# One-hot rows by group, projections over more banks, and a new queue order in the front of a fused attention and expert kernel

**Profile.** One profiled execution on the slowest core, in us unless ns is written; L12 is line 12 of the kernel. 1 busy time (PEld: TensorE's weight loads), 2 busy tenths in 40 slices (PEclk: granted clock), 3 DMA queues, 4 the chain that ended last, 5 costly groups with the idle time before them and its releaser, 6 DMA issues.

```text
span 1155.4 us, 23388 instructions
## 1 busy us (share of the span) xinstructions
PE 1100.5 (95%) x7090; PEld 896.3 (78%) x7090; DVE 927.0 (80%) x1872; ACT 883.7 (76%) x1574; POOL 334.1 (29%) x348
## 2 busy tenths in 40 slices
PE   7999888689999999999999999999998999999998
PEld 5787666579999999999999999999974555555555
DVE  7569999578878878887888788878866777887877
ACT  5674766677777777777777777777769999999997
POOL 3000001233333333333333333332305888710000
PEclk9999999899999999999999999999999999999999
DMA  7831114697888888878888988898859999921401
GB/s 293 280 122 38 37 37 128 232 378 271 290 303 299 269 309 295 292 271 313 298 290 279 307 297 280 293 300 305 273 190 234 158 156 146 146 55 46 138 1 37
DMA packets 97408, 250.92 MB, mean 217 GB/s; under 512 B 11600, under 2 KB 32208, under 8 KB 96976
## 3 DMA queue, kind: packets, MB, share of 16 engines
q1 hardware_dynamic: 77904, 195.77, 49.8%
q0 software_dynamic: 19456, 54.54, 19.2%
HBM read 190.96 MB, written 59.31 MB: 217 GB/s over the span
## 4 chain that ended last, share of the span: by engine, by line
PE 73%; DVE 12%; ACT 7%; DMA 3%; issue 3%; SPq 1%; ACTq 0%; DVEq 0%
PE psum L835 59%; PE psum L963 5%; PE psum L1048 4%; ACT ph L803 3%; PE psum L976 2%; ACT pf L801 2%; DVE reg_c L1152 2%; DVE mraw L1133 2%; DMA sraw<-wshared 2%; DVE mix_r L1142 1%; DMA k_dram<-bits 1%; DVE reg_b L1255 1%; PE psum L874 1%; DVE reg_b L1254 1%; DMA reg_b<-x 1%
## 5 line engine op out<-in xcount | busy, mean ns | idle before, releaser
L1297 DVE TENSOR_TENSOR ew_r<-eraw,ew_r 128x1024 fp32r<-128x1024 f32 (+1 forms) x256 | 245.1, 958 | 80.1 <-ACT ew_r L696 69.2
L835 PE MATMUL psum<-ew_r,xT_r 128*128 128x256 f32 x1536 | 215.9, 290 | 8.2 <-issue 8.2
L517 POOL COPY idx_now<-table 128x1 uint32 (+1 forms) x128 | 73.6, 575 | 502.9 <-DVE chosen L1318 336.5
L835 PE MATMUL psum<-ph,v_r 128*65 128x512 f32 (+3 forms) x640 | 217.7, 389 | 0.5
L696 ACT ACTIVATE ew_r<-eraw 128x1024 fp32r<-128x1024 f32 (+1 forms) x256 | 215.7, 843 | 2.8 <-issue 2.8
L1411 DVE TENSOR_TENSOR pl<-pf,ph 128x1024 fp32r<-128x1024 f32 (+1 forms) x160 | 176.3, 1118 | 51.3 <-ACT ph L803 48.4
L835 PE MATMUL psum<-sw_r,xst_r 128*128 128x256 f32 x1536 | 216.6, 291 | 0.6
L835 PEld LDWEIGHTS psum<-ew_r,xT_r 128*128 128x128 f32 x1536 | 192.2, 191 | 20.0 <-issue 8.4
L835 PEld LDWEIGHTS psum<-sw_r,xst_r 128*128 128x128 f32 x1536 | 193.2, 192 | 2.0 <-DVE sw_r L1302 2.0
L801 ACT ACTIVATE pf<-psum 128x1024 f32<-128x1024 f32 (+1 forms) x160 | 154.3, 979 | 13.4 <-PE psum L1048 12.7
L725 ACT ACTIVATE h_r<-psum 128x128 fp32r<-128x128 f32 x256 | 71.1, 278 | 121.3 <-PE psum L976 121.3
(11 more groups left out here) (166 smaller groups left out, 1618.3 us busy)
## 6 DMA issues: line engine op xcount, KB each, us to landing
eraw<-wexperts SPq DMA_DIRECT2D x128, 768.0 KB, 7.0
y_dram<-ysb SPq DMA_DIRECT2D x128, 256.0 KB, 5.4
sraw<-wshared SPq DMA_DIRECT2D x8, 768.0 KB, 8.2
v_dram<-vals SPq DMA_DIRECT2D x4, 1040.0 KB, 5.2
vraw<-v_dram SPq DMA_DIRECT2D x8, 520.0 KB, 7.7
reg_b<-x SPq DMA_DIRECT2D x4, 1024.0 KB, 9.2
xn_dram<-reg_b SPq DMA_DIRECT2D x4, 1024.0 KB, 4.8
xT_dram<-xnT SPq DMA_DIRECT2D x16, 256.0 KB, 4.3
```

Source lines behind the costliest of these rows:

```text
L517: own.step(pool.tensor_copy(idx_now[:, r:r + 1], table[:, bass.ds(s, 1)]))
L835: mm = pe.matmul(dst, lhs[a], rhs[b], start=first and n == 0, stop=last and n == 2)
L1297: dve.tensor_tensor(ew_r[f % 2][:, 1, cols], eraw[:, f % 4, cols], as_f32(ew_r[f % 2][:, 0, cols]), ALU.subtract).then_inc(done, 1)
```

**Starting point.**

| what | value |
|---|---|
| time, median of 3 | 1156.36 us (1153.14 to 1156.81) |
| profiled execution, its time | 1157.14 us |
| its span | 1155.4 us |
| TensorE matmuls, busy | 1100.5 us (95%) |
| VectorE, busy | 927.0 us (80%) |
| ScalarE, busy | 883.7 us (76%) |
| first expert matmul of slot 0 starts | 221.79 us |

**Task.**

```python
xn = layernorm(x)
xx = shift(xn) - xn                           # the token before, minus this one
xq, xk, xv = [(xn + xx * x_m) @ W_m.T for m in (q, k, v)]
qb, kb = schmitt_bits(xq), schmitt_bits(xk)   # a scan along time, then +-1
attn = softmax(causal(qb @ kb.T)) @ sigmoid(xv)
att_out = emb1 * attn + emb0 * (1 - attn)
dom = softmax(gelu(mean(xn) @ te_W1.T + b1) @ te_W2.T + b2) @ affinity.T
logits = xn @ Wr.T + 0.5 * dom
idx = top_k(logits + router_bias, 4)          # weights: softmax, renormalised over the four
ffn_out = sum_e combine[:, e] * (silu(xn @ Wg[e]) * (xn @ Wu[e])) @ Wd[e] + shared(xn)
out = x + att_out + ffn_out
```

**Modification.** The one-hot rows of a chunk are written by two comparisons on all 16 columns at once; the place and slot numbers are first copied in pairs to 16 bit, and the factor of the token number becomes four ScalarE passes per chunk. From the seventh projection group on, units go over six and at last eight banks, by a table. Bits have three buffers instead of two. The two last weight matrices are loaded earlier. The orders in all queues are written out anew. The buffers of the first slots lie where the front's memory is free early: the first shared part, the first expert's halves and the first token transposes are placed among the last groups, and three units of the last group come behind slot 0's transposes.

```diff
+        row_pairs = reg_b[:, 6784:6912].bitcast(F16).rearrange("p (h j n) -> p h j n", h=2, n=2)
...
+        BANKS = [(0, 1, 2, 3)] * 6 + [(4, 5, 0, 1), (2, 3, 4, 5), (0, 1, 2, 3), (4, 5, 0, 1), (2, 3, 0, 1), (4, 5, 7, 6)]
+        def bank_of(u):
+            return BANKS[u // DC][u % DC]
...
             # SyncE
+            load_weights(MATRICES[1])
             sp.dma_start(te1_sb, te1).then_inc(te_in, 16)
...
-            load_weights(MATRICES[1])
-            sp.wait_ge(w_low[MATRICES[0]], 1)
-            load_weights(MATRICES[2])
+                if g == 0:
+                    sp.wait_ge(w_low[MATRICES[0]], 1)
+                    load_weights(MATRICES[2])
...
-            for s in range(4):
-                load_expert(s, s)
-            store_bits(1, 0)
             sp.wait_ge(weight_out, 16)
             sp.wait_ge(xT_out, 16 * NT)
+            load_expert(0, 0)
             sp.dma_start(xtile[:, :, :], xT_dram[0]).then_inc(xtile_in, 16)
             load_shared(0)
-            for c in range(1, NCH):
-                store_bits(1, c)
+            for s in range(1, 4):
+                load_expert(s, s)
+            store_bits(0, NCH - 1)
+            store_bits(1, 0)
+            sp.wait_ge(mix_low, NG)
             load_shared(1)
...
             # ScalarE
+            def by_token(i):
+                act.wait_ge(placed, i + 1)
+                for t in range(TPC):
+                    mine = slot_h[i % 2][:, t * K:(t + 1) * K, :]
+                    ins = act.activation(mine, mine, ACT.Copy, scale=token[:, i * TPC + t:i * TPC + t + 1])
+                ins.then_inc(listed, 1)
...
-            for g in range(NCH, NG - 1):
-                both_bounds(g)
-                input_high(g + 2)
-                own_share(g + 3)
...
-                signs(g)
+            both_bounds(5, [0])
+            own_share(8)
+            signs(4)
+            both_bounds(5, [1])
+            input_high(7)
+            by_token(0)
+            both_bounds(5, [2, 3])
+            by_token(1)
...
+            act.wait_ge(proj_ps, 2 * NCH * DC)
+            shared_high(0)
+            both_bounds(8, [2, 3])
+            both_bounds(9, [0])
+            input_high(11)
...
             # TensorE
-            pe.wait_ge(qk_read, (NCH * 2 - 1) * DC + 1)
+            pe.wait_ge(qk_read, held_bank((NG - 1) * DC + 1) - NCH * DC + 1)
+            pe.wait_ge(qk_read, (NG - NCH - 1) * DC - 1)
             transpose_tokens(0, 0)
-            pe.wait_ge(qk_read, NCH * 2 * DC)
+            project(11, [1, 2, 3])
+            pe.wait_ge(qk_read, (NG - NCH - 1) * DC)
...
             # VectorE
             def places(i):
                 dve.wait_ge(onehot_ok, 1)
                 at_least(dve, list_ps, i - 1)
-                for j in range(TPC * K):
-                    t, k = i * TPC + j // K, j % K
-                    dve.tensor_scalar(place_h[i % 2][:, j, :], iota_h[:, :], lof[:, t, k:k + 1], None, ALU.is_equal)
-                    ins = dve.tensor_scalar(slot_h[i % 2][:, j, :], iota_h[:, :], hif[:, t, k:k + 1], token[:, t:t + 1], ALU.is_equal, ALU.mult)
-                ins.then_inc(listed, 1)
+                mine = slice(i * TPC * K, (i + 1) * TPC * K)
+                columns = iota_h[:, :].rearrange("p (a n) -> p a n", n=2).unsqueeze(1).to_broadcast([P, TPC * K, P // 2, 2])
+                for h, onehot in enumerate((place_h[i % 2], slot_h[i % 2])):
+                    ins = dve.tensor_tensor(onehot.rearrange("p j (a n) -> p j a n", n=2), columns,
+                                            row_pairs[:, h, mine].unsqueeze(2).to_broadcast([P, TPC * K, P // 2, 2]), ALU.is_equal)
+                ins.then_inc(placed, 1)
...
-            expert_low(0, 0, UP, eup_exp, eup_low)
-            expert_low(0, 0, DOWN, edn_high, edn_low)
-            tile_low(0)
-            shared_low(0)
-            scans(NG - 1)
-            tokens_low(0, 0)
+            shared_low(0)
+            input_low(11)
+            scans(9)
+            expert_low(0, 0, DOWN, edn_high, edn_low)
+            tile_low(0)
+            scans(10)
+            expert_low(0, 0, UP, eup_exp, eup_low)
+            tokens_low(0, 0)
             routing_share(0, 0)
+            scans(11)
```

More of the change, by code:

```diff
@@ L186, in build @@
                 w_r.append(sb("w_r2", [P, 2, DC, D], F32R, first))
-            bits = [sb(f"bits{b}", [P, DC, CH], BF16, front) for b in range(2)]
+            tail = sb("tail", [P, 1024], phase=front)
+            bits = [sb(f"bits{b}", [P, DC, CH], BF16, front) for b in range(NBITS)]
         xs = reg_b[:, :].rearrange("p (t d) -> p t d", t=NT)
@@ L280, in build @@
         bits_ok, v_out = sem("bits_ok"), sem("v_out")
-        bits_out = [sem("bits_out0"), sem("bits_out1")]
+        bits_out = [sem(f"bits_out{b}") for b in range(NBITS)]
         xT_out, xtile_in, gt_ps = sem("xT_out"), sem("xtile_in"), sem("gt_ps")
@@ L315, in later, with held_bank, bits_stored @@
             return n % NP, n >= NP
+        BANKS = [(0, 1, 2, 3)] * 6 + [(4, 5, 0, 1), (2, 3, 4, 5), (0, 1, 2, 3), (4, 5, 0, 1), (2, 3, 0, 1), (4, 5, 7, 6)]
+        def bank_of(u):
+            return BANKS[u // DC][u % DC]
+        def held_bank(u):
+            return max([v for v in range(u) if bank_of(v) == bank_of(u)], default=None)
+        def bits_stored(b):
+            return 16 * len(range(b, 2 * NCH, NBITS))
         SUMS, BACK, ADD = 3, 3, 6
@@ L424, in step @@
                     sp.wait_ge(edn_low, s + 1)
+                    if isinstance(s, int) and s == 0:
+                        sp.wait_ge(eup_low, 1)
                     load_expert(s + 4, f % 4)
@@ L434, in step @@
                     sp.wait_ge(eup_low, SLOTS)
-                    for b in range(2):
-                        sp.wait_ge(bits_out[b], 16 * NCH)
+                    for b in range(NBITS):
+                        sp.wait_ge(bits_out[b], bits_stored(b))
                     sp.wait_ge(v_out, 16 * NCH)
@@ L603, in input_high, with both_bounds @@
                 act.activation(mix_r[g % 2][:, 0], mraw[g % 2][:, :, :], ACT.Copy).then_inc(mix_high, 1)
-            def both_bounds(g):
-                for n in range(DC):
+            def both_bounds(g, parts=range(DC)):
+                for n in parts:
                     j, u = (g - NCH) * DC + n, g * DC + n
@@ L620, in signs, with values @@
                 act.wait_ge(scanned, (i + 1) * DC)
[L621 to L626, removed]
+                at_least(act, bits_out[i % NBITS], 16 * (i // NBITS))
+                act.activation(bits[i % NBITS][:, :, :], state, ACT.Sign, bias=below[:, :]).then_inc(bits_ok, 1)
+            def values(c, parts=range(TPC)):
+                for t in parts:
                     u = c * DC + t
@@ L641, in token_sums, with logits_out, task_hidden, task_exp @@
                 ins.then_inc(sums_ok, 1)
+            def by_token(i):
[4 more added lines that the diff above has]
+                ins.then_inc(listed, 1)
+            def logits_out():
+                act.wait_ge(lg_ps, 1)
+                act.wait_ge(xn_out, 16 * NCH)
+                act.activation(lg, psum[:, 4:6, :].rearrange("p b (t e) -> p (b t) e", e=E), ACT.Copy).then_inc(lg_read, 1)
+            def task_hidden():
+                act.wait_ge(h1_ps, 1)
+                for j in range(2):
+                    g = act.activation(h1[:, j:j + 1], psum[:, 6, j:j + 1], ACT.Gelu, bias=cols_sb[:, COL_B1 + j:COL_B1 + j + 1],
+                                       scale=1.0 / N)
+                g.then_inc(h1_ok, 1)
+            def task_exp():
+                act.wait_ge(z_ok, 1)
+                act.activation(td[:, 4:8], td[:, 0:4], ACT.Exp, bias=td[:, 8:9], accum_out=td[:, 9:10]).then_inc(z_exp, 1)
+            def routing_exp():
+                act.wait_ge(lg_shift, 1)
+                act.activation(ex, ex, ACT.Exp).then_inc(lg_exp, 1)
             def transposed_group(c):
@@ L676, in _ @@
-            act.activation(td[:, 4:8], td[:, 0:4], ACT.Exp, bias=td[:, 8:9], accum_out=td[:, 9:10]).then_inc(z_exp, 1)
-            weights_high(MATRICES[2])
-            values(2)
+            values(1, [1])
+            own_share(4)
+            values(1, [2])
+            input_high(3)
+            values(1, [3])
+            task_hidden()
+            own_share(5)
+            task_exp()
+            values(2, [0])
+            logits_out()
+            values(2, [1])
             input_high(4)
-            own_share(5)
@@ new lines, in _ @@
+            both_bounds(4, [0])
+            own_share(7)
+            both_bounds(4, [1])
+            input_high(6)
+            both_bounds(4, [2, 3])
+            both_bounds(5, [0])
[6 more added lines that the diff above has]
+            by_token(1)
+            both_bounds(6, [0])
+            own_share(9)
+            both_bounds(6, [1])
+            by_token(2)
+            both_bounds(6, [2])
@@ L693, in expert_high @@
+            signs(5)
+            input_high(8)
+            both_bounds(6, [3])
+            by_token(3)
```

(235 more changed lines are left out.)

136 lines of the change are left out of this document (62 added, 74 removed).

**Estimate beforehand.** TensorE bounds the kernel nearly everywhere, but a full VectorE sets the pace between projection groups. Recoverable: 13.9 + 10.4 = 24.3 us at most; three quarters, about 18 us, gave 1138 us, range 1128 to 1150.

**Outcome.** The edit saved 2.6% of the run time.

The kernel now takes 1126.95 us (median of 4 runs, 1125.23 to 1127.34) against 1156.59 us: a ratio of 0.9737, 95% interval 0.9716 to 0.9758, or 29.6 us less. The span of the profiled execution fell from 1155.4 to 1124.8 us.

A forecast was written before the change was run, and what follows sets the result against it.

The forecast's parts named there:

- 128 small comparisons: VectorE in the projections: removing them frees 35.8 us (19.8 + 16.0); with the eight replacements, VectorE gets 18 to 27 us back.
- the wait for the bounds: Between 60 and 262 us TensorE loses 13.9 us to bounds ScalarE has not copied out, which wait for VectorE's scans.
- the 9 us that the forecast had as its lower bound: Eight group-wide comparisons on VectorE: at most about 18 us, half of that if 16-bit operands run faster.
- the hand-over: From the projections to the first slots: TensorE loses 10.4 us; more banks and an earlier shared unit and last group address it.
- The discount of a quarter: Of at most 24.3 us recoverable on the path, three quarters taken, about 18 us, since queues stay in fixed order.
- The forecast's way to a slower kernel: 12 us of new ScalarE work blocks bounds and signs, first slots await the second shared load: about 1162 us; slower 0.06.

**Why the prediction was too careful.**

The forecast was 1138 us, between 1128 and 1150, and the kernel took 1126.95.

- **What bounds the front: right, with one wait missing.** The forecast said that TensorE starves between projection groups because VectorE is full, and that 128 small comparisons of 35.8 us are what to take out. It named the wait for the bounds, which ScalarE copies out of the banks. About 1 us inside that wait stood another, for the low part of the next input, which VectorE writes: with more banks alone in the old kernel the gaps stayed, up to 3.67 us, and the group of one of them started 0.1 us after that low part was written. Eight group-wide comparisons on 16-bit operands measured 9.4 us, 1.21 us each, near the 9 us that the forecast had as its lower bound; a subtraction of as many 32-bit elements took 2.28 us. The Trainium skill ("VectorE: DVE Perf Modes", "What auto-detection actually checks") says that an operation on two tensors handles two elements at a time if every tensor is 16-bit with step 1; the trace agrees, with 1.21 against 2.28 us, though no run here writes the comparison in 32 bits. The token factor on ScalarE measured 10.3 us (some 12 forecast), and TensorE had no gap beside it.
- **The main cause is VectorE's load.** With the group-wide comparisons alone in the old kernel, old order and old banks, the time fell from 1155.3 to 1141.9 us, and TensorE's gaps from 13.9 to 3.6 us. With the small comparisons put back into the new kernel the time rose by 18.1 us to 1145.1. More banks alone, under a full VectorE, gave 1154.3 against 1156.6 us, a ratio of 0.9986 whose interval reaches 1.
- **The step that failed is the size of what can be got back.** The forecast took TensorE's listed waits, 13.9 us for the bounds and 10.4 at the hand-over, 24.3 together, as the most there was, and then three quarters of it, 18 us. The median fell by 29.6 us, and slot 0 came 33.0 us earlier: the most is larger, and nearly all of it came. First, a wait costs more than itself: behind four of the six gaps the granted clock was at half, 1.2 GHz, and the group took about 12.8 instead of 11.16 us, 6.4 us together; with gaps of 0.4 to 1.3 us every group took 11.1 us at a granted clock of 1.00. Second, the hand-over was 11.7 us from the last projection to slot 0's first matmul, of which the forecast counted one wait of 8.2 and not the 2.9 ahead of the transposes (it had 2.2 us of a later slot in its 10.4 instead). 13.9 + 6.4 + 11.7 = 32.0 us of the 33.0 at slot 0 are accounted for in this way.
- **The discount of a quarter, for queues in fixed order, was the wrong guess.** The new order with six to eight banks left no gap between projections at all, and three units of the last group fill the time in which slot 0's tokens are converted. With the hand-over put back into the old order TensorE waited 10.8 us in one piece, slot 0 came at 199.99 instead of 188.80 us, and the kernel took 1132.8 us instead of 1126.95: the hand-over's share of the 29.6 us is 5.9 us by the medians, about 8 by the ratios to the kernel before (0.9808 against 0.9737).
- **The parts are not additive.** The comparisons alone gave 13.3 us, everything but them 10.2 us, and together 29.6. With the light VectorE and four banks for all but the last group the new order waited for bounds again and took 1139.1 us: the banks are worth 12.2 us there and 2.3 us, with an interval that reaches none, under a full VectorE in the old order. A third bits buffer showed no gain: 1126.9 us with two. What the earlier weight loads and the new places of buffers give by themselves stays open.
- **What was given back.** 33.0 us at slot 0 became 30.6 us of span: about 1.8 us go in the first slots and 1.0 behind the slots. A new wait of 3.3 us stands in slot 0, where VectorE runs the last group's scans ahead of slot 0's hidden rows; with the old order of the hand-over it was not there. That is the price of starting slot 0 before the last group is done. The forecast's way to a slower kernel, to about 1162 us, for which it added up no rows, was ScalarE blocked by its new work and a late shared load. It did not come: ScalarE's wait ahead of the signs fell from 34.1 to 0.2 us, and its waits for shared weights in the first slots from 4.6 to 3.4 us.

**What to carry to other kernels.**

Where TensorE waits for a copy, follow the wait one engine further: here ScalarE's copies stood in its queue behind signs that waited 27.6 us for VectorE's scans, and taking small instructions from VectorE did what more banks could not. Count a removable gap as the gap plus the slow matmuls behind it, and ask which wait would show if the listed one were gone; and measure a hand-over from the last instruction of one stage to the first of the next, not by its one listed wait. Test buffers and order with the load already lightened, since their worth changes with it.

**What was not expected of the hardware.**

TensorE's clock was at half after some short waits and not after others: the groups behind waits of 2.26 and 2.07 us took 12.75 and 12.79 us, the group behind one of 2.08 us took 11.16. With four banks in the new kernel even a wait of 1.86 us was followed by 12 matmuls in 4.61 us, at a granted clock of 0.73 and then 0.55. So equal gaps did not cost the same, and the total has to be read from the groups' durations.
